# First convolution of a graph layer: bias folded into the row weights, in-place normalisation in four buffers, statistics three groups ahead

**Profile.** How to read it: one execution, slowest core, us unless ns; L and a number is a source line. 1 busy time by engine, 2 the same in 40 slices (tenths; PEclk the granted TensorE clock), 3 DMA queues, 4 the chain that set the end, 5 groups by cost and what they waited for, 6 DMA issues and landing times.

```text
span 3294.6 us, 78637 instructions
## 1 busy us (share of the span) xinstructions
PE 3081.2 (94%) x23962; PEld 2977.4 (90%) x23963; DVE 2553.0 (77%) x8033; ACT 1722.4 (52%) x3532; POOL 2071.5 (63%) x2361
## 2 busy tenths in 40 slices
PE   0999999999997999999999971999999999999998
PEld 0999999999997999999999971899999899999997
DVE  5888778888874999999999986677776676766765
ACT  1888888888884666666666640232222232222222
POOL 3555566555554565555666521788887787777774
PEclk9999999999998999999999985999999999999999
DMA  3666666666665888888888860212222222222110
GB/s 104 166 181 184 184 183 185 185 185 185 184 171 157 238 238 235 236 234 238 236 238 239 238 162 12 42 41 43 45 42 43 43 51 50 45 47 48 42 39 15
DMA packets 471219, 447.55 MB, mean 136 GB/s; under 512 B 171791, under 2 KB 426262, under 8 KB 471169
## 3 DMA queue, kind: packets, MB, share of 16 engines
q1 hardware_dynamic: 342721, 259.26, 28.0%
q0 software_dynamic: 126048, 184.62, 22.9%
q10 hardware_dynamic: 2400, 3.15, 0.3%
HBM read 317.89 MB, written 130.78 MB: 136 GB/s over the span
## 4 chain that ended last, share of the span: by engine, by line
PE 77%; POOL 9%; issue 7%; DVE 4%; DMA 2%; ACT 0%; SPq 0%; POOLq 0%; DVEq 0%; ACTq 0%
PE ps L1279 15%; PE ps L1277 15%; PE ps L1278 15%; PE ps L1291 14%; PE ps L1284 6%; PE ps L1430 3%; PE ps L1429 3%; PE ps L1431 3%; POOL sb_X L385 3%; PE ps L1298 3%; POOL sb_SG L385 2%; POOL result L464 2%; POOL rest_rows L471 1%; DVE sb_G L934 1%; DVE sb_U L1027 1%
## 5 line engine op out<-in xcount | busy, mean ns | idle before, releaser
L661 DVE TENSOR_TENSOR sb_U<-ps,sb_U 128x500 fp32r<-128x500 f32 x800 | 502.7, 670 | 170.0 <-ACT sb_U L1100 168.4
L385 POOL DMA_INDIRECT sb_GB<-hidden,sb_idx x500 | 517.9, 1036 | 176.2 <-issue 176.2
L385 POOL DMA_INDIRECT sb_G<-in_x,sb_idx x500 | 513.5, 1027 | 176.1 <-issue 175.5
L1100 ACT ACTIVATE sb_U<-ps 128x500 fp32r<-128x500 f32 x800 | 437.3, 587 | 283.2 <-PE ps L1291 210.2
L1250 ACT ACTIVATE sb_GL<-ps,sb_fb_col 128x500 f32<-128x500 f32 x416 | 282.0, 678 | 431.6 <-PE ps L1431 398.5
L1291 PE MATMUL ps<-sb_S,sb_GB 128*128 128x100 f32 x4000 | 481.2, 276 | 27.5 <-ACT sb_GB L1119 19.5
L1291 PEld LDWEIGHTS ps<-sb_S,sb_GB 128*128 128x128 f32 x4000 | 468.7, 194 | 28.7 <-issue 17.4
L1277 PE MATMUL ps<-sb_f_hi,sb_U 128*125 128x256 f32 x1664 | 473.3, 284 | 1.8 <-DVE sb_U L1029 1.7
L1278 PE MATMUL ps<-sb_f_lo,sb_U 128*125 128x256 f32 x1664 | 468.2, 281 | 0.0
L1279 PE MATMUL ps<-sb_f_hi,sb_U 128*125 128x256 f32 x1664 | 468.2, 281 | 0.0
L1243 ACT ACTIVATE sb_CTH<-ps 128x500 fp32r<-128x500 f32 x106 | 56.7, 586 | 546.9 <-PE ps L1284 546.9
(11 more groups left out here) (272 smaller groups left out, 8993.0 us busy)
## 6 DMA issues: line engine op xcount, KB each, us to landing
sb_X<-in_x SPq DMA_DIRECT2D x200, 448.0 KB
hidden<-sb_O SPq DMA_DIRECT2D x100, 448.0 KB
sb_XN<-hidden SPq DMA_DIRECT2D x100, 448.0 KB
result<-sb_O SPq DMA_DIRECT2D x100, 448.0 KB
sb_X<-in_x SPq DMA_DIRECT2D x200, 52.0 KB
sb_edge_tab<-edge_records SPq DMA_DIRECT2D x500, 2.0 KB
sb_G<-in_x,sb_idx POOLq DMA_INDIRECT x500
sb_GB<-hidden,sb_idx POOLq DMA_INDIRECT x500
```

The source lines that it names most:

```text
L385: gp.indirect_dma_start(out=out_t[:, j], out_offset=None, in_=table, in_offset=bass.IndirectOffsetOnAxis(ap=offsets[:, j:j + 1], axis=0), ...
L661: v.tensor_tensor(lo[:, s, d, :], banks[bank][:, 0:GN], hi[:, s, d, :].bitcast(fp32), ALU.subtract).then_inc(e["lo"], 1)
L1100: s_.activation((XTH if own else ATH)[:, s, d, :], banks[bank][:, 0:GN], ACT.Copy).then_inc(e["hi"], 1)
```

**Old kernel.**

| | before |
|---|---|
| median of 3 runs | 3294.0 us (3292.71 to 3297.71) |
| profiled execution | 3296.34 us, span 3294.6 us |
| PE busy | 3081.2 us (94%) |
| DVE (VectorE) busy | 2553.0 us (77%) |
| ACT (ScalarE) busy | 1722.4 us (52%) |
| POOL (GpSimd) busy | 2071.5 us (63%) |
| chain that ended last | PE 77%, POOL 9%, issue 7%, DVE 4%, DMA 2% |
| first neighbour products of the first convolution | 76.81 us |
| waits from 95 to 1005 us: GpSimd's source cast for ScalarE's GB | 180.6 us, 96 times |
| same stretch: VectorE's statistics for the gathers | 71.2 us, 97 times |
| same stretch: VectorE's statistics for the row loads | 17.7 us, 27 times |

**Computes.**

```python
# x: 50000 x 256 rows; src, dst: 50000 edges, sorted by dst
def _sage_conv(x, src, tgt, W_l, b, W_r):
    agg = _mean_aggregate(x, src, tgt, x.shape[0])   # mean of x[src] over the edges of each target
    return agg @ W_l + b + x @ W_r
def gnn(x, ...):
    h = relu(_sage_conv(x, src, tgt, W1_l, b1, W1_r))
    return _sage_conv(h, src, tgt, W2_l, b2, W2_r)
x = x + gnn(_layernorm(x), ...)
x = x + ffn(_layernorm(x)[None], ...)[0]   # router, top half of the rows, gelu MLP 256-1024-256
```

**Modification.**

- The bias product of the first convolution is gone. At set-up, `W1_r` becomes `W1_r + (b1 - column sums of W1_r) / 256`, and the rows are normalised with 1 added to every element, which gives the same sum.
- X and XN become one tile of four buffers, and G and GB another; ScalarE normalises in place.
- A row load waits for the transposes four groups back (before: the normalisation two groups back); a gather waits for the neighbour products four groups back (before: the normalisation two groups back). Gathers 2 and 3 wait for the end of the set-up tables.
- VectorE computes statistics three groups ahead (before: two), and one small operation more per group. ScalarE's square root moves ahead of the normalisations.

```diff
+        X4, G4 = sb("X", [P, 4, TN, D]), sb("G", [P, 4, TE, D])
+        X, XN, G, GB = X4[:, 0:2], X4[:, 2:4], G4[:, 0:2], G4[:, 2:4]
...
-            def load_x(g, s, first):
+            def load_x(g, s4, first):
                 if not first:
-                    sp.wait_ge(a["xn"], g - 1)
-                load_rows(sp, X[0:R, s], rows_of(x, g), a[f"x{s}"])
+                    sp.wait_ge(a["T"], KD * (g - 3))
+                load_rows(sp, X4[0:R, s4], rows_of(x, g), a[f"x{s4}"])
...
                 if not first:
-                    pool.wait_ge(a["gn"], g - 1)
+                    pool.wait_ge(a["A"], KD * (g - 3))
+                edge_sources(g, s4, a["idx"])
+                fetch(G4[:, s4], x, idx[:, s4], a[f"ga{s4}"])
...
+            for g in range(4):
+                if g == 2:
+                    pool.wait_ge(q["fix_ok"], 1)
+                gather_x(g, g, 0, True)
...
+            dve.wait_ge(q["w1r"], 1)
+            after(v.tensor_tensor(fold[:, :], b1_row[:, :], banks[3][:, 0:D], ALU.subtract), st)
+            w1r_stage = weights[convs.index("w1r")][2]
+            for k in range(KD):
+                part_k = w1r_stage[:, k * D:(k + 1) * D]
+                last = v.scalar_tensor_tensor(part_k, fold[:, :], 1.0 / D, part_k, ALU.mult, ALU.add)
+            last.then_inc(q["w1r"], 1)
...
+                v.tensor_scalar(own_shift[:, s, :], NMR[0:R, s, 0:TN], 1.0, None, ALU.add)
                 v.tensor_tensor(NMR[:, s, TN:], NMR[:, s, TN:], number, ALU.mult).then_inc(a["nme"], 1)
...
-            def turn_a(g, s, turn, first=False):
-
-                edge_ends(g + 1, 1 - s, a, first)
-                rstd_a(g + 1, 1 - s)
+            def turn_a(g, s, next_s4=None, next_turn=None, first=False, last=False):
+
+                if not last:
+                    edge_ends(g + 1, 1 - s, a, first)
+                    rstd_a(g + 1, 1 - s)
                 low_parts(g, s, a, range(2 * KD))
-                stats_a(g + 2, s, turn + 1)
+                if next_s4 is not None:
+                    stats_a(g + 3, next_s4, next_turn)
 
             stats_a(0, 0, 0)
             rstd_a(0, 0)
             edge_ends(0, 0, a, True)
             stats_a(1, 1, 0)
...
+            stats_a(2, 2, 0)
...
                 for k in range(TN):
-                    last = s_.activation(XN[0:R, s, k, :], X[0:R, s, k, :], ACT.Identity, bias=NMR[0:R, s, k:k + 1],
-                                         scale=RR[0:R, s, k:k + 1])
+                    rows = X4[0:R, s4, k, :]
+                    last = s_.activation(rows, rows, ACT.Identity, bias=own_shift[:, s, k:k + 1], scale=RR[0:R, s, k:k + 1])
...
+            def turn_a(g, s4, turn, stage, last=False):
+
+                s = s4 % 2
                 high_parts(g, s, a, stage < 2, range(2 * KD))
-                norm_edges(g + 1, 1 - s, stage < 1)
-                norm_rows(g + 1, 1 - s, stage < 1)
+                if not last or s4 < 2:
+                    sqrt_a(g + 2, s)
+                if not last or s4 < 3:
+                    norm_edges(g + 1, (s4 + 1) % 4)
+                    norm_rows(g + 1, (s4 + 1) % 4)
                 if stage > 1:
                     relu_a(g - 2, s, turn - 1, stage < 4)
-                sqrt_a(g + 2, s)
...
+            w1r_stage = weights[convs.index("w1r")][2]
+            for k in range(KD):
+                last = t.matmul(banks[3][:, 0:D], ones[:, :], w1r_stage[:, k * D:(k + 1) * D], start=(k == 0), stop=(k == KD - 1))
+            last.then_inc(q["w1r"], 1)
...
             def dense(s, bias, wl, wr_, done):
                 for k in range(TN):
                     o = banks[4 + 2 * s + k // 2][0:R, (k % 2) * D:(k % 2) * D + D]
-                    t.matmul(o, ones_r[:, 0:R], bias_r[:, bias, :], start=True, stop=False)
+                    if bias is not None:
+                        t.matmul(o, ones_r[:, 0:R], bias_r[:, bias, :], start=True, stop=False)
                     for d in range(KD):
                         at = slice(R * k, R * k + R)
-                        three(o, XTH[:, s, d, at], XTL[:, s, d, at], w_hi[wr_][:, d, :], w_lo[wr_][:, d, :], False)
+                        three(o, XTH[:, s, d, at], XTL[:, s, d, at], w_hi[wr_][:, d, :], w_lo[wr_][:, d, :], False,
+                              bias is None and d == 0)
...
-                dense(s, 0, "w1l", "w1r", a["D"])
+                dense(s, None, "w1l", "w1r", a["D"])
```

More of the change, by code:

```diff
@@ L74, in gnn_ffn_kernel @@
         fb2_row = sb("fb2_row", [R, D])
-        convs = ("w1l", "w1r", "w2l", "w2r")
+        convs = ("w1l", "w2l", "w2r", "w1r")
         w_hi = {n: sb(n + "_hi", [P, KD, D], f32r) for n in convs}
@@ L79, in gnn_ffn_kernel @@
         f2_hi, f2_lo = sb("f2_hi", [P, KH, D], f32r), sb("f2_lo", [P, KH, D], f32r)
[L80 to L83, removed]
+        bias_in = sb("bias_in", [2, 1, D])
+        bias_h = sb("bias_h", [2, 1, D])
+        bias_hi = sb("bias_hi", [2, 1, D], f32r)
+        bias_r = sb("bias_r", [P, 1, D], f32r)
+        b1_row, fold = sb("b1_row", [P, D]), sb("fold", [P, D])
         fb1_col = sb("fb1_col", [P, KH])
@@ L90, in gnn_ffn_kernel @@
         stat = sb("stat", [R, NC, 4])
-        X, XN = sb("X", [P, 2, TN, D]), sb("XN", [P, 2, TN, D])
-        G, GB = sb("G", [P, 2, TE, D]), sb("GB", [P, 2, TE, D])
+        X4, G4 = sb("X", [P, 4, TN, D]), sb("G", [P, 4, TE, D])
+        X, XN, G, GB = X4[:, 0:2], X4[:, 2:4], G4[:, 0:2], G4[:, 2:4]
         O = sb("O", [R, 2, TN, D])
         S = sb("S", [P, 2, TE, NE])
-        idx = sb("idx", [P, 2, TE], u32)
+        idx = sb("idx", [P, 4, TE], u32)
         edge_at = sb("edge_at", [P, 2, TE])
@@ L99, in gnn_ffn_kernel @@
         RT, RR, RP, NMR = (sb(n, [P, 2, TN + TE]) for n in ("RT", "RR", "RP", "NMR"))
+        own_shift = sb("own_shift", [R, 2, TN])
         wdot = sb("wdot", [R, 2, TN])
@@ L153, in gnn_ffn_kernel @@
         banks = [ctx.enter_context(nc.psum_tensor(f"ps_{i}", [P, 512], fp32)) for i in range(8)]
-        q = sems("q_", "dst_in src_in near_in pool_step pool_const bias_ld w_ld w_hi w_lo ends dram_out ends_in carries "
-                       "rest_set rest_out fix_ok fix_ga place listed carry_ld blk_last_ok blk_all blk_idx row_in lo_done lo_in rec_done rec_out dve_step near_set waited")
-        a = sems("a_", "x0 x1 rec0 rec1 rec2 rec3 st0 st1 ga0 ga1 idx stats aggr sqrt rstd nmr nme xn gn S T A D hi lo h")
+        q = sems("q_", "w1r dst_in src_in near_in pool_const bias_ld w_ld w_hi w_lo ends dram_out ends_in carries "
+                       "rest_out fix_ok fix_ga place listed carry_ld blk_last_ok blk_all blk_idx row_in lo_in tables rec_out dve_step cleared waited")
+        a = sems("a_", "x0 x1 x2 x3 rec0 rec1 rec2 rec3 st0 st1 ga0 ga1 ga2 ga3 idx stats aggr sqrt rstd nmr nme xn gn S T A D hi lo h")
         fix_names = "done free rec idx in step aggr sqrt op sums rows row_step row_aggr row_sqrt row_in T lo D res st landed"
@@ L189, in gnn_ffn_kernel @@
         weights = [(w, KD, stage[:, n * KD * D:(n + 1) * KD * D], w_hi[c], w_lo[c])
-                   for n, (c, w) in enumerate(zip(convs, (W1_l, W1_r, W2_l, W2_r)))]
+                   for n, (c, w) in enumerate(zip(convs, (W1_l, W2_l, W2_r, W1_r)))]
         weights += [(F1, KD, stage[:, :], f1_hi, f1_lo), (F2, KH, stage[:, :], f2_hi, f2_lo)]
@@ L197, in _ @@
             sp.dma_start(src_i, src_blk).then_inc(q["src_in"], 16)
-            sp.wait_ge(q["near_set"], 1)
+            sp.wait_ge(q["cleared"], 2)
             sp.dma_start(near_i[1:R, 0:1], dst_blk[0:R - 1, EB - 1:EB]).then_inc(q["near_in"], 16)
@@ L210, in _ @@
             sp.dma_start(carry_in[:, :], carry_dram.rearrange("c p -> p c")).then_inc(q["carry_ld"], 16)
-            sp.wait_ge(q["rec_done"], 1)
+            sp.wait_ge(q["tables"], 1)
             sp.dma_start(rec[0:E, :].rearrange("(p j) w -> p j w", p=R), stat[:, :, :]).then_inc(q["rec_out"], 16)
             sp.dma_start(rec[E:E + EC, :], pad_rec[:, :]).then_inc(q["rec_out"], 16)
-            sp.wait_ge(q["rest_set"], 1)
+            sp.wait_ge(q["cleared"], 1)
             sp.dma_start(rest_dram.rearrange("(p a) w -> p (a w)", p=R),
                          no_row[:, 0:2 * (REST_OCTS + 1) * OCT]).then_inc(q["rest_out"], 16)
-            sp.wait_ge(q["lo_done"], 1)
+            sp.wait_ge(q["tables"], 2)
             sp.dma_start(lo_dram.rearrange("(p k) -> p k", k=TN), lo_i[:, :]).then_inc(q["dram_out"], 16)
@@ L246, in _ @@
                 load_records(g, g)
-                if g < 2:
-                    load_x(g, g, True)
+                load_x(g, g, True)
             for g in range(4):
-                load_x(g + 2, g % 2, False)
                 if g >= 3:
                     store_h(g - 3, (g - 3) % 2)
+                load_x(g + 4, g, False)
                 load_records(g + 4, g)
@@ L255, in _ @@
                 for n in range(4):
-                    load_x(4 * i + n + 2, n % 2, False)
-                    store_h(4 * i + n - 3, (n + 1) % 2)
```

(131 more changed lines are left out.)

**Effect.** New time over old: 1.0128, so slower.

The changed kernel takes 3337.62 us (median of 4 runs, 3331.62 to 3342.77) against 3295.4 us before in the same comparison: ratio 1.0128, 95% interval 1.0108 to 1.0147. It is slower by about 42 us. The profiled execution, with a span of 3341.1 us, is the longest of the four.

The account below looks back on a forecast made before the run. The prediction took TensorE to set the pace of the first convolution. From 3294 us it took 48 for the bias products and added 6 for the longer start and 2 for the fold: 3254 us, range 3240 to 3270.

Parts of the forecast that it names:

- The saving of the bias products: First convolution, TensorE: removing four bias products takes 0.48 us off each group, to about 8.75 us; 48 us over 100 groups.
- no other part becomes the limit: First convolution: VectorE stays near 7.7 us per group, ScalarE's work is unchanged, GpSimd is not the limit; TensorE sets the pace.
- four buffers start gathers earlier relative to their use: First convolution: gathers and row loads start earlier relative to use, removing some VectorE waits but no PE time.
- The strongest way to slower: Statistics wait on gathers held by neighbour products four groups back; 9.7 us a group, about 3350 us; slower overall given 0.07.
- The longer start: Start: group 2's statistics stand ahead of group 1's scales, which come some 6 us later, with PE idle meanwhile.
- The gather of group 2: Start: this gather comes some 1.2 us earlier, as it waits for no normalisation.
- The 2 us for the fold in the set-up: Ahead of the tables: about three small VectorE operations and two handoffs, partly paid by halved bias work, add 2 us.

**Why the prediction was wrong.**

The main cause of the measured 42 us is a loop across all engines, three groups long, that the change closed. SyncE fetches the edge records of group g+4 only after the store of group g-3, which waits for its relu, and the row load of g+4, which waits for the transposes of group g; the gathers of g+4 wait for the records, the statistics of g+4 for the gathers, and since they now stand ahead of the scales of group g+3 in VectorE's program, the normalisation of g+3 and the relu of g behind it wait too. One round took 29.16 us in the trace, 9.72 us a group, where TensorE needs 8.74. Fetching the records one group sooner, with all else kept, took the kernel from 3337.6 to 3257.5 us; putting the statistics back to two groups ahead, with the fold, the four buffers and the in-place normalisation kept, took it to 3244.9 us. Putting the store behind the records was not enough (3331.9 us): the fetch then waited behind the row load, for the transposes.

Point by point:

- The saving of the bias products, 0.48 us a group and 48 us in all, was right as a cost of TensorE. With the statistics back at two groups ahead a group takes 8.74 us against 9.22 before, and that kernel is 49.9 us faster than the one before. In the changed kernel itself the saving is worth nothing: with four products with zeros put back per group it took 3337.3 us, as without.
- The step that failed was that no other part becomes the limit and TensorE goes on setting the pace, argued from busy time: 7.5, 7.8 and 5.5 us per group for VectorE, ScalarE and GpSimd against 8.75 for TensorE. The busy times were even true, as these engines are less busy in the changed kernel than before. What took the place of TensorE as the limit was the loop, 9.65 us a group in the mean. The length of such a loop is made of waits and latencies as well as of work: here 7.8 us of SyncE's issuing, 1.6 us of a record transfer, 10 us of gathers. SyncE, which has no busy time on the page, was not counted at all.
- The statement that four buffers start gathers earlier relative to their use failed for the same reason. The buffers allow it, but the gathers waited for records in 79 groups (191.6 us) and for their buffer in 14 (26.5 us). The use, meanwhile, had moved a group nearer, and VectorE's wait for gathers rose from 71.2 to 209.8 us.
- The strongest way to slower was nearly this one: statistics that wait on late gathers, low parts late, 9.7 us a group, about 3350 us. The pace was 9.65 us and the time 3338, and TensorE did wait for low parts, 68.1 us in 73 places. It blamed the wait for the neighbour products four groups back, which is not what held the gathers, so that its figures came so near is in part luck; and with 0.07 it was given too little.
- The longer start, 6 us for the statistics of group 2 ahead of the scales of group 1, was right in its mechanism and a little small: group 1's products start at 93.24 us against 85.44, and group 2 at 104.63 against 97.66, 7 us later. The gather of group 2 was taken to be there 1.2 us earlier. GpSimd did turn to it 1.3 us earlier (75.51 us against 76.85), but the statistics of its rows began 0.9 us later than before (86.84 us against 85.94). The 2 us for the fold in the set-up were not there: group 0's products start at 76.47 us against 76.81 before. That the halved work on the other bias paid for it is likely, but no run shows it.
- A delay of 3.2 us before group 4 was not foreseen. It is the same loop: GpSimd waits 10.3 us there for the records of group 5, which SyncE fetches behind the row load that waits for the transposes of group 1. After the stop, of 3.0 us, TensorE's granted clock falls to the 1.2 GHz level for part of the group (0.84 in the mean), and group 4 takes 10.44 us without a gap.

The Trainium skill, in "Perfetto Trace Analysis", section "Optimization Strategy", says that a gap that repeats on the engine that should be saturated can mean too little room for the next tile, by the number of buffers. Here the gap, mostly 0.2 to 1 us, which stood before 74 of some 95 groups, came with more buffers than before, and closed with the same buffers when one fetch was issued sooner, so the number of buffers was not its cause. The same section advises to find what the blocked instruction waits for and which instruction updates that semaphore; done step by step from TensorE's gap, this leads round the loop.

**What to carry to other kernels.**

When work is moved further ahead on an in-order engine, everything behind it in program order inherits its waits. So before costing such a change follow one group's data once round, through the queue that issues the transfers too, add up the latencies, and divide by the number of groups that the round spans. The result must stay below the time of the slowest engine. Moving one stage a group further ahead can take a group out of the divisor, and that can cost more than the engine time saved: 29 us over three groups is 9.7 us, over four it would be 7.3 by this estimate. A fetch that depends on nothing should not be issued behind a store or a load that waits for a late part of the pipeline; behind which of the two it stood made 6 us of difference here, one group sooner made 80.

**What the runs showed that was not expected.**

SyncE's issuing is not free. In the changed kernel one group's store, row load, five table reads and five record fetches took from 507.00 to 514.75 us, most of a group's time, although the records are 2 KB each. Before, the records were fetched behind a store and a row load too, but GpSimd waited only 0.6 us in all for them, against 191.6 us in the changed kernel.

A wait on TensorE can cost more than its own length. With the store put behind the records, TensorE stood still for 1.5 to 3 us ahead of 14 groups, and after seven of these stops its granted clock fell to the 1.2 GHz level for part of the group, which made the group 1.7 to 1.9 us longer. The idle time on the page does not show this, as TensorE is busy meanwhile.
